# A four-layer graph network in a software pipeline: TensorE's loop over 14 rounds written out, the other engines' loops kept

### What does this kernel compute?

```python
h = relu(layernorm(x));  x = x + norm_adj @ (h @ W0) + b0
h = relu(layernorm(x));  q, k, v = h @ Wq.T, h @ Wk.T, h @ Wv.T
rel = adj.T * (q @ k.T);  x = x + (rel / norm(rel, axis=-1)) @ v
h = relu(layernorm(x));  o = attention(h, w_qkv, mask=adj) @ w_proj + b_proj;  x = x + o + layernorm(o)
h = relu(layernorm(x));  x = x + attention(h, Wq3, Wk3, Wv3, mask=adj)
```

### Which lines change?

The loop over rounds 2 to 15 on TensorE becomes a Python loop: its instruction stream holds the 14 rounds one after the other, with constants in the place of the loop register. The order and the number of matmuls and waits are the same. The loops on VectorE, ScalarE, GpSimd and the DMA queue (SyncE) stay as they are.

```diff
@@ -604,8 +604,8 @@
 
             body(0, None, None)
             body(1, 0, None)
-            with pe.Fori(2, GROUPS) as i:
-                body(i, i - 1, i - 2)
+            for g in range(2, GROUPS):
+                body(g, g - 1, g - 2)
             body(None, GROUPS - 1, GROUPS - 2)
             body(None, None, GROUPS - 1)
```

### Where does the old version spend its time?

One profiled execution on the slowest core, in us unless ns is written; L12 is line 12 of the kernel. 1 busy time (PEld: TensorE's weight loads), 2 busy tenths in 40 slices (PEclk: granted clock), 3 DMA queues, 4 the chain that ended last, 5 costly groups with the idle time before them and its releaser, 6 DMA issues.

```text
span 2368.3 us, 46182 instructions
## 1 busy us (share of the span) xinstructions
PE 2230.7 (94%) x16753; PEld 1232.3 (52%) x16753; DVE 1674.8 (71%) x2827; ACT 1018.8 (43%) x1649; POOL 952.8 (40%) x1438
## 2 busy tenths in 40 slices
PE   7899999999999999999999999999999999999977
PEld 4455555545555555555545555455555545555534
DVE  4686767767677776676867677776677867767765
ACT  3534434444444434444444344444444444344423
POOL 4253434425343353444434344253433434444332
PEclk9899999999999999999999999999999999999988
DMA  4200000000000100000000000100001000000000
GB/s 165 89 1 24 15 19 20 1 29 9 19 20 1 37 1 19 19 11 27 1 24 15 19 20 1 33 6 19 20 1 37 1 20 19 18 21 1 15 5 18
DMA packets 26410, 49.65 MB, mean 21 GB/s; under 512 B 3520, under 2 KB 3520, under 8 KB 26176
## 3 DMA queue, kind: packets, MB, share of 16 engines
q1 hardware_dynamic: 26176, 46.45, 6.0%
HBM read 29.66 MB, written 16.78 MB: 20 GB/s over the span
## 4 chain that ended last, share of the span: by engine, by line
PE 66%; DVE 19%; issue 9%; ACT 4%; POOL 1%; DVEq 0%; DMA 0%; SPq 0%; ACTq 0%; POOLq 0%
PE bank_p L272 39%; PE bank_b L272 14%; DVE pt_lo L1091 4%; PE bank_s L440 4%; DVE bn L957 4%; PE bank_b L330 2%; DVE q_lo L1049 2%; PE bank_b L374 2%; ACT pt_hi L730 2%; DVE work L1112 2%; DVE x_late L1116 2%; PE bank_w L448 1%; DVE ht_b_lo L971 1%; PE bank_w L413 1%; DVE ht_a_lo L971 1%
## 5 line engine op out<-in xcount | busy, mean ns | idle before, releaser
L1349 POOL TENSOR_SCALAR var_eps<-mean_var 128x1 f32<-128x1 f32 x320 | 78.1, 244 | 885.1 <-DVE mean_var L960 882.1
L272 PE MATMUL bank_p<-ht_a_hi,Q_hi 128*128 128x512 f16 x512 | 207.1, 404 | 48.4 <-issue 30.8
L1367 POOL TENSOR_TENSOR work<-work,row_max 128x512 f32<-128x512 f32 x128 | 133.4, 1042 | 193.9 <-DVE row_max L1078 193.7
L272 PE MATMUL bank_p<-ht_a_lo,Q_hi 128*128 128x512 f16 x512 | 205.9, 402 | 0.0
L272 PE MATMUL bank_p<-ht_a_hi,Q_lo 128*128 128x512 f16 x512 | 205.4, 401 | 0.0
L1091 DVE SCALAR_TENSOR_TENSOR pt_lo<-bank_w,pt_hi 64x512 f16<-64x512 f32 x256 | 176.3, 689 | 41.0 <-ACT pt_hi L730 37.2
L1352 POOL TENSOR_TENSOR rstd<-var_eps,neg_half 128x1 f32<-128x1 f32 x320 | 191.2, 598 | 26.6
L272 PE MATMUL bank_p<-ht_a_hi,K_hi 128*128 128x512 f16 x512 | 194.2, 379 | 4.8 <-DVE q_lo L1049 4.3
L272 PE MATMUL bank_p<-V_hi,ht_a_hi 128*128 128x512 f16 x512 | 194.1, 379 | 0.0
L272 PE MATMUL bank_p<-ht_a_lo,K_hi 128*128 128x512 f16 x512 | 194.0, 379 | 0.0
L272 PE MATMUL bank_p<-ht_a_hi,K_lo 128*128 128x512 f16 x512 | 194.0, 379 | 0.0
(11 more groups left out here) (171 smaller groups left out, 6030.0 us busy)
## 6 DMA issues: line engine op xcount, KB each, us to landing
x_in<-in_x_dram SPq DMA_DIRECT2D x64, 256.0 KB, 2.6
out_dram<-x_late SPq DMA_DIRECT2D x64, 256.0 KB, 2.0
x_mid<-in_L_gnn_weight_dram SPq DMA_DIRECT2D x1, 1024.0 KB, 7.5
x_late<-in_L_gnn_Wq_dram SPq DMA_DIRECT2D x1, 1024.0 KB, 10.8
work<-in_L_gnn_Wk_dram SPq DMA_DIRECT2D x1, 1024.0 KB, 13.0
x_mid<-in_L_gnn_Wv_dram SPq DMA_DIRECT2D x1, 1024.0 KB, 8.1
x_late<-in_L_gnn_w_qkv_dram SPq DMA_DIRECT2D x1, 1024.0 KB, 5.2
work<-in_L_gnn_w_qkv_dram SPq DMA_DIRECT2D x1, 1024.0 KB, 7.5
```

The lines of the kernel that those rows point to most:

```text
L272: mm = pe.matmul(dst, lhs[a], rhs[b], start=(n == 0), stop=(n == 3 * len(pairs) - 1))
L1367: pool.tensor_tensor(heads, heads, row_max[:, t, :].unsqueeze(2).broadcast_to((P, H, N)), ALU.subtract).then_inc(sub_ready[L], 1)
```

### How long did it take before?

| | before |
|---|---|
| measured time, median of 3 runs | 2368.65 us (2365.67 to 2369.95) |
| span of the profiled execution | 2368.3 us |
| PE busy | 2230.7 us, 94% |
| VectorE busy | 1674.8 us, 71% |
| ScalarE busy | 1018.8 us, 43% |
| GpSimd busy | 952.8 us, 40% |
| chain that ended last | PE 66%, DVE 19%, issue 9%, ACT 4%, POOL 1% |
| instruction queues | q8 2.57 MB, q14 0.63 MB |

### What happened to the run time?

Change in run time: -2.2%.

| | before | after |
|---|---|---|
| time, median of 4 runs | 2369.3 us (2365.67 to 2371.15) | 2318.09 us (2316.02 to 2318.72) |
| ratio | | 0.9778, 95% interval 0.9764 to 0.9792 |
| span of the profiled execution | 2368.3 us | 2315.9 us |

What follows compares the result with a forecast made beforehand. TensorE was taken to set the time; of 5.5 us per return 2.7 us would be lost again, leaving 13 x 2.8 = 36 us, leaned up to 40 us: forecast 2328 us, range 2298 to 2355.

Steps and rivals of the forecast that it cites:

- That TensorE bounds the kernel and that its returns are dear: Whole loop: TensorE sets the time, busy 94% of the span; its 13 returns cost 5.5 us each, 71 us in all.
- That the price is a stop and then a lower clock: At TensorE's loop return: it waits 3.06 us before the first query matmul, then its clock is 0.50 for some microseconds.
- That VectorE's return would come to the fore: Round boundary: VectorE's return, hidden today behind TensorE's, delays x_late and pt_lo by about 3.1 us, so TensorE waits.
- The term that was mis-sized: VectorE's return at each round boundary, taken as about 3.1 us, loses 2.7 us of the 5.5 us.
- The way to the slower side: TensorE's new waits lower its clock, late evacuations hold up key stage: 0.5 us more lost per round, 2375 us; slower 0.03.

### Why the forecast held, and what it mis-sized

The main cause: at each of the 13 returns of its loop TensorE stood still for over 3 us and then ran at the lower clock. That cost about 5.5 us each, of which the straight stream gives back 4.1 us. A stretch with a return took 143.44 us, the same stretch of the pipeline 139.37 us when TensorE was written out, and 137.98 us at the loop's entry, where no engine returns. 13 x 4.1 = 53 us; measured were 51.2 us, from 2369.3 to 2318.1 us. (The two profiled executions differ by 52.4 us. The 13 stretches took 1866.9 and 1812.9 us, 54.0 us less; the part behind them is 1.8 us longer in the changed kernel's trace, where the clock stayed low for longer after a wait. In the other five traces that part agrees within 0.8 us.)

- *That TensorE bounds the kernel and that its returns are dear* held. With two rounds in a turn of the loop, and so 6 returns in place of 13, the kernel took 2342.4 us, 4.05 us for each return more than the straight stream, and two successive stretches took 139.6 and 144.0 us, without and with a return. As this loop keeps its registers, the gain is the return's and not that of constants on TensorE.

- *That the price is a stop and then a lower clock* held. The stop was read from one return, 3.06 us, which is the shortest of the 13. TensorE's waits before the first query matmul in the kernel before (us in total, times, longest) were:

```profile
PE bank_p L272 <- issue: 30.8, 9, 4.6
PE bank_p L272 <- DVE pt_lo L1091: 13.8, 4, 3.6
```

  Together they are the 13 returns, 3.4 us in the mean. In nine of them the profile names no releaser at all. In the other four it names pt_lo (VectorE's copy of the turned weights), of which the prediction said that it ends only after the matmul starts; that row holds four evacuations and shows only when the last one ends. The changed kernel settles it: there the same matmul starts at 1482.95 us, before the first of the four (1483.78 us).

  Behind the stop TensorE ran at 0.50 of its clock. With no branch, but a pause of 2.83 us put in its place, the clock fell to 0.50 as well, a round took 143.36 us and the kernel 2366.55 us. 143.36 is 5.4 us over the 137.98 us of the entry: 2.83 us are the pause itself, and the other 2.5 us go with the clock, as the twelve query products behind the pause took 5.10 us and in the changed kernel 2.59 us. For the returns the sum is 143.6 us in the mean, 5.6 us over the entry, of which 3.4 us are the stop. So some two fifths of what a return costs are not spent in the return but behind it.

  That the stop is a fetch of instructions is likely, but not shown. The loop of 13 returns fetched 157 packets on TensorE's instruction queue, that of 6 returns 148, the straight stream 134. In each of the 13 stops one such packet of 16 KB moved (in the longest two), within 1 us of the stop's start; in the 13 pauses that were put in its place this happened once. The Trainium skill, "Runtime: NRT & Kernel Launch", section "Instruction fetch mechanics", says that prefetch is purely sequential and that a taken branch out of the window in store forces a fetch before execution goes on. The packets agree; the page has no figure for the price, which was 3.06 to 4.61 us here. TensorE went on only 2.5 us or more after the packet, and what fills that time no run shows.

- *That VectorE's return would come to the fore* held: behind its pt_lo VectorE paused 1.53 us in the changed kernel, and 0.04 us at the entry. Before, TensorE's longer return covered it. With VectorE alone written out the kernel took 2366.6 us, 0.11% less; with VectorE written out beside TensorE 2291.4 us, 26.7 us less than with TensorE alone.

- *The term that was mis-sized* is what VectorE's return takes away again. The forecast set it at 2.7 us of the 5.5, by giving VectorE the 3.1 us that TensorE's return took; it measured 1.4 us (139.37 us a round, 137.98 us the entry). VectorE's return took 1.46 to 1.77 us, about half of TensorE's, and one new wait of 1.00 us on TensorE carried most of it. ScalarE's return did not show at all (it idled 0.78 us for TensorE's product, and 0.77 us at the entry). So the gain was 51 us where 40 were forecast. The price of one engine's branch was taken for another's, though no row measured it.

- *The way to the slower side*, new waits that lower the clock again, did not come about: the new wait was 1.00 us, and a round in the changed kernel had a clock of 1.00, at its start too.

- With VectorE written out as well, a round fell to 137.46 us, 0.5 us below the entry of before, which no return can explain. VectorE's loop rounds each had a pause of 0.29 us before an evacuation (a copy out of PSUM) that TensorE waits for, and these 14 pauses vanished, as they did with VectorE alone written out; the entry fell to 137.66 us in both. That they are register arithmetic is an inference.

### What carries over to other kernels?

Look at a loop's entry: the first pass has no return, so its length beside a later pass gives the whole price of one, the clock's part included. When several engines return at the same boundary, the longest return can cover the others, as TensorE's covered VectorE's here: writing out VectorE first gained 0.11%, and 1.15% behind TensorE. After the longest one is gone the next comes up; read that next one's own price from a row, and expect the second edit to pay only behind the first. A pause on TensorE at a round's boundary costs more than its length wherever the clock falls behind it: here 2.8 us of waiting cost 5.4 us.

### What was not expected of the hardware?

A return stopped TensorE for 3.06 to 4.61 us and VectorE for 1.46 to 1.77 us; the reason for the difference is open. The loop fetched more instruction bytes than the straight stream: 2.57 MB against 2.20 MB on TensorE's queue, and 77 packets against 33 on q14 with VectorE's loop and without it. TensorE's clock was at 0.50 in the first 3 us behind each of the 13 pauses of 2.83 us that were put in its straight stream, where there is no branch.
